# Turning the masked products by DMA, as two planes of 16-bit halves, instead of by TensorE

### Which function is being tuned?

```python
def reference(x, w_gate, w_up, w_down, W_gate, W_up, W_down):   # x (4, 512, 1024), hidden width 2752
    xn = _layernorm(x)
    # first net: the half of each token's silu values that is smallest in magnitude is set to 0
    s = silu(einsum('bsh,ih->bsi', xn, w_gate))
    _, idx = top_k(-abs(s), int(0.5 * 2752))
    s = s with s[idx] = 0
    s = (s * einsum('bsh,ih->bsi', xn, w_up)) @ w_down.T
    # second net
    g = silu((silu(xn @ W_gate.T) * (xn @ W_up.T)) @ W_down.T)
    return x + s * g
```

### What was edited?

The transposes on TensorE are gone. For each of the six groups VectorE copies the low 16-bit halves of the group's float32 words into one plane, ScalarE the high halves into a second; SyncE issues one transposing DMA over both planes (2,048 halves of each partition, 512 KB; the last group half of that), ahead of a weight load in its queue; and VectorE and ScalarE put the halves back together as float32 in `hid_raw`. From there the high and low parts are made as before, from SBUF and not from PSUM. The planes and `hid_raw` lie in the space of `keys`, which is free by then, and the turned planes in that of `hid_a_hi`. A group's split stands at an earlier tile than its transposes did (`TURN_SLOT`), and the join three tiles after the split.

```diff
--- before.py
+++ after.py
@@ -97,7 +98,8 @@
 assert CHECK_SLOT < MASK_SLOT < AD0 and BD0 + 2 < MASK_SLOT
 
 
-TURN_SLOT = [AD0 - LAST - 1, AD0 - LAST] + [AD0 + LAST + 3 * g for g in range(TURNS - 2)]
+TURN_SLOT = [AD0 - 6, AD0 - 4] + [AD0 - 1 + 3 * g for g in range(TURNS - 2)]
+TURN_LAG = 3
 
 
 
@@ -123,10 +125,6 @@
 def part_end(part):
 
     return B0 + 2 * part_chunks(part).stop if part < PARTS - 1 else BD0
-
-
-def turn_bank(g):
-    return 2 if g == 1 else 0
 
 
 def slot(m):
@@ -202,7 +200,15 @@
         prods = at("prods", [NJ, NT, P], F32, prods_at)
         prod_bits = prods[:, :, :, :].bitcast(U32)
         hid_a_lo = at("hid_a_lo", [NJ, TB], F32R, prods_at)
-        hid_a_hi = at("hid_a_hi", [NJ, TB], F32R, take(NJ * TB * 4))
+        hid_a_hi_at = take(NJ * TB * 4)
+        hid_a_hi = at("hid_a_hi", [NJ, TB], F32R, hid_a_hi_at)
+
+
+        turned_words = at("turned_words", [NJ * TB * 2], U16, hid_a_hi_at)
+        group_words = SLAB_TILES * TB * 2
+        words = [at(f"words{n}", [group_words], U16, key_at + 2 * n * group_words) for n in range(2)]
+        raw_at = key_at + 4 * group_words
+        hid_raw = [at(f"hid_raw{n}", [SLAB_TILES, TB], F32, raw_at + 2 * n * group_words) for n in range(2)]
 
 
         hid_b_at = take(NJ * TB * 4)
@@ -301,7 +307,11 @@
         tie_step = sem("tie_step")
         masked = sem("masked")
 
-        turned = sem("turned")
+        low_split = sem("low_split")
+        high_split = sem("high_split")
+        turned = [sem(f"turned{n}") for n in range(2)]
+        low_joined = sem("low_joined")
+        high_joined = sem("high_joined")
         hid_a_split = sem("hid_a_split")
         hid_a_high = sem("hid_a_high")
         bd_mm = sem("bd_mm")
@@ -318,6 +328,23 @@
             else:
                 engine.wait_ge(hi_act, m)
 
+        def group_width(g):
+            c = slab_chunks(g)
+            return (c.stop - c.start) * P * NT
+
+        def half_of_prods(g, h):
+
+            c, n = slab_chunks(g), group_width(g)
+            got = prods[:, c, :, :].bitcast(U16).rearrange("p c t (f h) -> p t c f h", h=2)[:, :, :, :, h]
+            return words[g % 2][:, h * n:(h + 1) * n].rearrange("p (t c f) -> p t c f", t=NT, f=P), got
+
+        def half_of_raw(g, h):
+
+            c, n = slab_chunks(g), group_width(g)
+            begin = c.start * TB * 2 + h * n
+            put = hid_raw[g % 2][:, 0:c.stop - c.start, :].bitcast(U16).rearrange("p c (t f h) -> p t c f h", t=NT, h=2)[:, :, :, :, h]
+            return put, turned_words[:, begin:begin + n].rearrange("p (t c f) -> p t c f", t=NT, f=P)
+
         block = ctx.enter_context(nc.Block())
 
         @block.sync
@@ -339,6 +366,13 @@
                 q = slot(m)
                 if m == 1:
                     load_x(1)
+                if m - RING in TURN_SLOT:
+                    g = TURN_SLOT.index(m - RING)
+                    begin, n = slab_chunks(g).start * TB * 2, 2 * group_width(g)
+                    sp.wait_ge(low_split, g + 1)
+                    sp.wait_ge(high_split, g + 1)
+                    sp.dma_start_transpose(turned_words[:, begin:begin + n].rearrange("p (b n) -> p b n", n=P),
+                                           words[g % 2][:, 0:n]).then_inc(turned[g % 2], 16)
                 if m >= RING:
 
                     sp.wait_ge(tiles_done, m - RING + 1)
@@ -482,19 +516,6 @@
                     ins = pe.matmul(dst, lo, xnT[:, 0, k, :], start=False, stop=(k == KC - 1))
                 ins.then_inc(tiles_done, 1)
 
-            def turn(g):
-
-                if g == 0:
-                    pe.wait_ge(masked, 2 * NT)
-                if g >= 2:
-                    pe.wait_ge(hid_a_split, g if g > 2 else 1)
-                c = slab_chunks(g)
-                for n in range(c.stop - c.start):
-                    for t in range(NT):
-                        at_col = n % 2 * TB + t * P
-                        ins = pe.transpose(ps[:, turn_bank(g) + n // 2, at_col:at_col + P], prods[:, c.start + n, t, :], ident[:, :])
-                ins.then_inc(turned, 1)
-
             for part in range(PARTS):
                 if part < B_PAIRS:
 
@@ -535,14 +556,11 @@
 
             pe.wait_ge(hid_b_ready, PARTS - 3)
             for c in range(NJ - LAST):
-                if BD0 + c in TURN_SLOT:
-                    turn(TURN_SLOT.index(BD0 + c))
                 weights(BD0 + c)
                 pe.wait_ge(hid_b_ready, part_of(c) + 1)
                 for piece in B_PIECES:
                     ins = down(BD0 + c, c, piece, hid_b_hi, hid_b_lo)
                 ins.then_inc(tiles_done, 1)
-            turn(TURN_SLOT.index(AD0 - LAST))
             for c in range(NJ - LAST, NJ):
                 weights(BD0 + c)
             pe.wait_ge(hid_b_ready, PARTS)
@@ -563,15 +581,11 @@
                     if t == 0:
                         weights(AD0 + c)
                         pe.wait_ge(hid_a_split, c // SLAB_TILES + 1)
-                    if t == NT - 1 and c == 0:
-                        pe.wait_ge(hid_a_split, 2)
                     for piece in OUT_PIECES[2 * t:2 + 3 * t]:
                         ins = down(AD0 + c, c, piece, hid_a_hi, hid_a_lo)
                     if t == NT - 1:
                         ins.then_inc(tiles_done, 1)
             for c in range(LAST, NJ - LAST):
-                if AD0 + c in TURN_SLOT:
-                    turn(TURN_SLOT.index(AD0 + c))
                 weights(AD0 + c)
                 pe.wait_ge(hid_a_split, c // SLAB_TILES + 1)
                 for piece in OUT_PIECES:
@@ -640,17 +654,33 @@
                     act.activation(hid_b_lo[TAIL:P, c, :], hid_b_raw[0:TAIL, c, :], ACT.Copy)
                     act.activation(hid_b_hi[0:TAIL, c, :], hid_b_raw[0:TAIL, c, :], ACT.Copy).then_inc(hid_b_high, 1)
 
+            def split_high_words(g):
+
+                act.wait_ge(masked, 2 * NT)
+                if g >= 2:
+                    act.wait_ge(turned[g % 2], 16 * (g // 2))
+                put, got = half_of_prods(g, 1)
+                act.activation(put, got, ACT.Copy).then_inc(high_split, 1)
+
+            def join_high_words(g):
+
+                act.wait_ge(turned[g % 2], 16 * (g // 2 + 1))
+                if g >= 2:
+                    act.wait_ge(hid_a_split, g - 1)
+                put, got = half_of_raw(g, 1)
+                act.activation(put, got, ACT.Copy).then_inc(high_joined, 1)
+
             def hid_a_hi_group(g):
-                act.wait_ge(turned, g + 1)
-                b0 = turn_bank(g)
+                act.wait_ge(low_joined, g + 1)
+                act.wait_ge(high_joined, g + 1)
+                raw = hid_raw[g % 2]
                 if g < NS:
-                    act.activation(hid_a_hi[:, slab_chunks(g), :].rearrange("p c n -> p (c n)"),
-                                   ps[:, b0:b0 + 2, :].rearrange("p b n -> p (b n)"), ACT.Copy).then_inc(hid_a_high, 1)
-                else:
-
-                    act.activation(hid_a_hi[:, NJ - 2, :], ps[:, b0, 0:TB], ACT.Copy)
-                    act.activation(hid_a_lo[:, NJ - 1, :], ps[:, b0, TB:2 * TB], ACT.Copy)
-                    act.activation(hid_a_hi[0:TAIL, NJ - 1, :], ps[0:TAIL, b0, TB:2 * TB], ACT.Copy).then_inc(hid_a_high, 1)
+                    act.activation(hid_a_hi[:, slab_chunks(g), :], raw[:, :, :], ACT.Copy).then_inc(hid_a_high, 1)
+                else:
+
+                    act.activation(hid_a_hi[:, NJ - 2, :], raw[:, 0, :], ACT.Copy)
+                    act.activation(hid_a_lo[:, NJ - 1, :], raw[:, 1, :], ACT.Copy)
+                    act.activation(hid_a_hi[0:TAIL, NJ - 1, :], raw[0:TAIL, 1, :], ACT.Copy).then_inc(hid_a_high, 1)
 
             def count(n):
 
@@ -705,7 +735,10 @@
                     if m == part_end(part) + 1:
                         hid_b_hi_part(part)
                 for g in range(TURNS):
-                    if m == TURN_SLOT[g] + 1:
+                    if m == TURN_SLOT[g]:
+                        split_high_words(g)
+                    if m == TURN_SLOT[g] + TURN_LAG:
+                        join_high_words(g)
                         hid_a_hi_group(g)
                 if m == AD0:
 
@@ -866,16 +899,30 @@
 
             def hid_a_lo_group(g):
                 dve.wait_ge(hid_a_high, g + 1)
-                b0 = turn_bank(g)
+                raw = hid_raw[g % 2]
                 if g < NS:
-                    dve.tensor_tensor(hid_a_lo[:, slab_chunks(g), :].rearrange("p c n -> p (c n)"),
-                                      ps[:, b0:b0 + 2, :].rearrange("p b n -> p (b n)"),
-                                      hid_a_hi[:, slab_chunks(g), :].bitcast(F32).rearrange("p c n -> p (c n)"),
+                    dve.tensor_tensor(hid_a_lo[:, slab_chunks(g), :], raw[:, :, :], hid_a_hi[:, slab_chunks(g), :].bitcast(F32),
                                       ALU.subtract).then_inc(hid_a_split, 1)
                 else:
```

(27 more changed lines are left out.)

### What does the profiler show before the change?

The page is one execution under the profiler, slowest core; times in us unless marked ns, Lnnn a source line. Parts: engine busy times, 40 slices in busy tenths (PEclk is TensorE's granted clock), DMA queues, the critical chain, the costliest instruction groups (busy, mean ns, idle before and its releaser), DMA issues.

```text
span 378.0 us, 5575 instructions; the slowest of 8 cores (375.4 to 378.0 us)
## 1 busy us (share of the span) xinstructions
PE 368.9 (98%) x2253; PEld 328.8 (87%) x2253; DVE 254.7 (67%) x385; ACT 250.3 (66%) x253; POOL 255.2 (68%) x111
## 2 busy tenths in 40 slices
PE   6999999999998999999999999999999999999996
PEld 6688888987886899999999999998888878888885
DVE  5789232079999999998789789682799462526203
ACT  3684344476996988997998998678953554544300
POOL 1686543795976959879868979876899525525404
PEclk9999999999999999999999999999999999999999
DMA  7975565775664655656565656666566627655303
GB/s 194 317 264 184 203 178 157 212 226 181 202 191 163 197 194 178 212 176 213 176 205 185 205 185 202 186 193 197 194 194 183 199 73 253 222 178 174 117 2 111
DMA packets 20762, 70.62 MB, mean 187 GB/s; under 512 B 2304, under 2 KB 3584, under 8 KB 20736
## 3 DMA queue, kind: packets, MB, share of 16 engines
q1 hardware_dynamic: 20736, 70.26, 58.8%
HBM read 69.21 MB, written 1.05 MB: 186 GB/s over the span
## 4 chain that ended last, share of the span: by engine, by line
PE 82%; DVE 11%; DMA 3%; ACT 2%; issue 1%; SPq 0%; DVEq 0%
PE ps L481 10%; PE ps L482 10%; PE ps L480 10%; PE ps L521 10%; PE ps L522 10%; PE ps L523 10%; PE ps L464 5%; PE ps L466 5%; PE ps L465 5%; DVE below L896 5%; PE ps L396 3%; DMA w_raw<-w_au 2%; DMA w_raw<-w_ag 2%; PE ps L495 1%; DVE w_lo L813 1%; DVE prods L839 1%
## 5 line engine op out<-in xcount | busy, mean ns | idle before, releaser
L743 POOL TENSOR_TENSOR w_lo<-w_raw,w_hi 128x1024 fp32r<-128x1024 f32 (+2 forms) x102 | 250.7, 2480 | 107.8 <-ACT w_hi L597 97.0
L597 ACT ACTIVATE w_hi<-w_raw 128x1024 fp32r<-128x1024 f32 (+1 forms) x130 | 133.3, 1048 | 54.4 <-DMA w_raw<-wd_a 23.8
L896 DVE TENSOR_SCALAR_CACHE_REDUCE below<-keys,cand 128x2752 uint8<-128x2752 f32 x31 | 95.2, 3071 | 0.0
L480 PE MATMUL ps<-xnT,w_hi 128*128 128x256 f32 x344 | 95.0, 276 | 0.0
L481 PE MATMUL ps<-xnT,w_hi 128*128 128x256 f32 x344 | 95.0, 276 | 0.0
L482 PE MATMUL ps<-xnT,w_lo 128*128 128x256 f32 x344 | 94.9, 276 | 0.0
L658 ACT ACTIVATE signs<-keys,cand 128x2752 bf16<-128x2752 f32 x31 | 80.1, 2585 | 8.8 <-DVE cand L907 8.6
L813 DVE TENSOR_TENSOR w_lo<-w_raw,w_hi 128x1024 fp32r<-128x1024 f32 (+1 forms) x29 | 53.8, 1862 | 22.7 <-ACT w_hi L597 22.7
L481 PEld LDWEIGHTS ps<-xnT,w_hi 128*128 128x128 f32 x344 | 64.6, 188 | 0.0
L480 PEld LDWEIGHTS ps<-xnT,w_hi 128*128 128x128 f32 x344 | 64.6, 188 | 0.0
L482 PEld LDWEIGHTS ps<-xnT,w_lo 128*128 128x128 f32 x344 | 64.6, 188 | 0.0
(11 more groups left out here) (114 smaller groups left out, 373.7 us busy)
## 6 DMA issues: line engine op xcount, KB each, us to landing
w_raw<-w_b SPq DMA_DIRECT2D x43, 512.0 KB, 3.4
w_raw<-wd_b SPq DMA_DIRECT2D x22, 512.0 KB, 4.7
w_raw<-wd_a SPq DMA_DIRECT2D x22, 512.0 KB, 4.0
w_raw<-w_ag SPq DMA_DIRECT2D x20, 512.0 KB, 5.7
w_raw<-w_au SPq DMA_DIRECT2D x20, 512.0 KB, 4.5
x_res<-x SPq DMA_DIRECT2D x4, 256.0 KB, 5.3
w_raw<-w_ag_rest SPq DMA_DIRECT2D x4, 192.0 KB, 2.7
w_raw<-w_au_rest SPq DMA_DIRECT2D x4, 192.0 KB, 3.9
```

Of the source, the lines that this page charges most:

```text
L480: pe.matmul(dst, hi, xnT[:, 0, k, :], start=(k == 0), stop=False)
L597: act.activation(w_hi[q][:, 0:w], w_raw[q][:, 0:w], ACT.Copy).then_inc(hi_act, 1)
L743: pool.tensor_tensor(w_lo[q][:, 0:w], w_raw[q][:, 0:w], w_hi[q][:, 0:w].bitcast(F32), ALU.subtract).then_inc(lo_pool, 1)
L896: dve.tensor_scalar(below[:, :], keys[:, DVE_T, :], cand_f[:, DVE_T:DVE_T + 1], 0.0, ALU.is_lt, ALU.add, accum_out=counts[:, DVE_T:DVE_T + ...
```

### How fast was the old version?

| what | value |
|---|---|
| the profiled execution's own time | 379.76 us |
| span of its slowest core (all cores 375.4 to 378.0) | 378.0 us |
| granted TensorE clock, mean of a core | 0.997 to 1.000 |
| TensorE busy | 368.9 us (98%) |
| VectorE busy | 254.7 us (67%) |
| ScalarE busy | 250.3 us (66%) |
| GpSimd busy | 255.2 us (68%) |
| DMA queue of SyncE | 70.26 MB, 58.8% of 16 engines' span |
| low part of a weight tile on GpSimd, L743, mean | 2.48 us |
| high part of a weight tile on ScalarE, L597, mean | 1.05 us |
| chain that ended last | PE 82%, DVE 11%, DMA 3%, ACT 2% |

### What happened to the run time?

The edit cost 0.73% of the run time.

The changed kernel takes 382.96 us (median of 6 runs), the kernel before in the same rounds 379.68 us. The ratio of the two is 1.0073, with a 95% interval of 1.0054 to 1.0093: 0.7% or 2.8 us slower. Two of the six executions, at 422 and 434 us with one die at a lower clock, are left out of the ratio; the other four lie between 381.97 and 383.15 us, with a median of 382.5 us. The profiled execution has a span of 380.2 us on its slowest core, core 6; the spans of all cores are 378.2 to 380.2 us and their mean clocks 0.987 to 0.995.

The account below looks back on a forecast made before the run. TensorE was taken to bound the kernel from 285 us to the end; removing transposes saves 5 x 0.88 + 0.45 = 4.9 us, with added copies and transfers hidden beside that path. Forecast 375.7 us, range 374.4 to 396 us.

Parts of the forecast that it names:

- Taking the transposes off TensorE gives 4.9 us: On TensorE, removing six groups of transposes saves about 0.88 us per group of eight, half for the last: 4.9 us.
- the prediction's sum: TensorE's saving, 5 x 0.88 + 0.45 = 4.9 us, all on the path that sets the end.
- VectorE and ScalarE have room for the copies: Each group adds two copies per engine, 1.1 to 2.5 us each; the engines are busy 4.5 and 4.8 us in 8.
- A turn may fill the queue for 5.6 us before weight tiles starve TensorE: In SyncE's queue, 3.4 us per turn plus 12 us of allowed load lateness over 5.5 turns allows 5.6 us each.
- If a turn takes as long as a load, or twice that, everything stays hidden: In SyncE's queue, a load fills the sixteen engines about 1.7 us; turns that long or double cost no time.
- The budget: Weight loads, issued 19.5 us before use and ready after 7.5 us, can be 12 us late; 5.6 us allowed per turn.
- The strongest way to the other side: Turns of 10 us delay weight loads, starving TensorE 24 us, less 4.9 us saved: 399 us; chance of slower overall 0.37.

### Why was the prediction wrong?

The prediction was 375.7 us and faster; measured were 382.96 us, slower by 0.7% in the ratio to the kernel before.

The main cause is the order of work on ScalarE. `silu_g`, the silu of the second net's output, frees the PSUM banks that the last stage writes. In the changed kernel it stands behind two steps that wait for transfers: the join of the second turned group (its halves put back together as float32), and the rounding of a weight tile whose load is queued behind that group's turn on SyncE. With them ahead of it, TensorE stood still for 3.5 to 5.5 us (5.3 us on the slowest core) and then lost another 2.5 us at half clock. With `silu_g` moved ahead of both (and the split of the third group with it), and every transfer and copy left in, the kernel took 375.81 us, 1.2% less than the kernel before (interval 0.8 to 1.5%). With `silu_g` ahead of the join alone it took 382.13 us, ahead of the rounding alone 381.26 us, both slower than the kernel before.

Point by point:

- *Taking the transposes off TensorE gives 4.9 us.* Nearly: with `silu_g` out of the way the kernel gained 4.4 us (0.9883 of 379.8 us), and its last stage, from its first matmul to its last, took 60.1 to 60.5 us on seven cores where the kernel before took 63.2, about the 3.1 us that the prediction's sum has for the four groups turned there. (The forecast of 375.7 us is 4.5 us below the 380.23 us; the 0.4 us by which that falls short of the sum have no reason given, and they don't matter here.)
- *VectorE and ScalarE have room for the copies.* They have. On the slowest core a split took 0.7 us on VectorE and 1.04 us on ScalarE, a join up to 2.3 and about 1.4 us, where 1.1 to 2.5 us were estimated (another core has a join of 2.7), and the run with `silu_g` moved ahead, which gained, has them all.
- *A turn may fill the queue for 5.6 us before weight tiles starve TensorE.* This held as far as it was tried. On the slowest cores the queue's share rose from 58.8% of 378.0 us to 64.7% of 380.2 us, 23.7 us for 5.5 turns or 4.3 us each. One core is a rough measure; the mean of all eight is 223.9 us before and 243.3 to 249.4 us in the five runs with turns, which makes 3.5 to 4.6 us a turn. In the changed kernel no wait of TensorE in the last two stages was for a weight tile.
- *If a turn takes as long as a load, or twice that, everything stays hidden.* This is the step that failed. The turns landed in 4.6 to 8.6 us (median 5.8), loads of the kernel before in 4.0, and a turn filled the queue for 3.5 to 4.6 us, a load for 1.7. So the condition was about met, if a little overrun, and it wasn't hidden. The budget counted how late a weight tile may come for TensorE (12 us). It didn't ask what else stands behind the new waits, and behind the later loads, in the program of ScalarE, which takes its steps in order. `silu_g` had 1.6 us to spare (done at 309.3 us, needed at 310.9), and without the two groups of transposes ahead of it TensorE wants it some 1.8 us sooner. The sum had it at nothing. In its place the runs showed 5.3 us of waiting for it and 2.5 us of half clock behind that, against 4.9 us saved.
- *The strongest way to the other side: turns of 10 us starve TensorE of weight tiles, 399 us.* It was not that, and that time lay outside the prediction's own range, which ended at 396 us. Six plain copies in place of the turns still left the kernel 0.4% slower (381.12 us), and slow turns with a better order left it 1.2% faster.
- *The clock* was not in the prediction. With 44 transposes of no use put into the gap TensorE's clock stayed full and the time was 380.55 us, 2.2 us less than the changed kernel by the ratios (1.0016 and 1.0073, each known to about 0.002). Of the loss on the slowest core's path, a third is this.

The Trainium skill (Advanced Engine Details and Errata, "X-Bar Transpose (TRN2)") has transposing transfers as fast as ordinary ones. These traces don't bear that out: for the same bytes from and to the same places, the six turns of a core landed in a median of 4.7 to 6.1 us by core in the changed kernel (5.8 on the slowest), and the six copies in 4.1 to 5.4 us (4.3 on the slowest). The queue was busy for 243.3 to 249.4 us in the runs with turns and 230.1 us with the copies (means of eight cores), 2.4 to 3.5 us more for each turn of 512 KB.

### What carries over to other kernels?

When a step that waited for an engine close by is made to wait for a transfer, list what stands behind it in the program of each engine that waits, the queue that issues the transfer included, and take the slack of each of those; the step's own consumer may have plenty to spare and its neighbour in the order 1.6 us, as here. Look first for work that frees a buffer for the busiest engine, and put it ahead of every wait on a transfer; here the same change was 0.7% slower or 1.2% faster by the place of `silu_g`'s two instructions, with one split, on ScalarE.

### What did the runs show of the hardware?

- A transposing DMA keeps the queue that issues it: SyncE's entry lasted 2.6 to 6.5 us for 512 KB on the slowest core of the changed kernel, 6.8 us in the run with `silu_g` moved ahead of both steps and up to 7.5 us with it ahead of the rounding alone, where the entry of a weight load is 0.33 us and that of a plain copy of the same size 0.47 us in the median. Loads behind it in the same queue go out that much later. What sets the length of an entry no run shows.
- It moves the data in small packets: 11,456 more for 2.89 MB, 2,083 for each 512 KB, all of them under 512 bytes, where the six plain copies added 864, or 157 for each.
- After 5.3 us of standing still TensorE ran its next twelve matmuls at steps of 0.43 us (1.2 GHz) and then at 0.23 us again (2.4 GHz); with 44 matmuls of no use in that gap it ran at 0.23 us throughout (0.34 us for the first step). With the join alone moved behind `silu_g`, three cores stood still for 1.8 to 2.5 us and kept the steps of 0.23 us, and the other five, after 2.5 to 5.0 us, fell to 0.43 us for a while.
